# Unread matmuls between attention and experts: 23 behind the output projection instead of 15, and none instead of 5 in front of the experts' first turnings

## The diff under test

In the front half's `start`, the count of unread matmuls behind the output projection goes from 15 to 23. In the experts' half, the 5 unread matmuls in front of `turn(0, 0)` are left out.

```diff
@@ -1284,7 +1284,7 @@
                     rest(turn(b, "aT", attended, range(1, DC)))
                     for i in range(NT):
                         project_attended(b, i, (1,))
-                    for _ in range(15):
+                    for _ in range(23):
                         pe.matmul(plan[("aT", 1)].ap[:, :], ident_bf[:, :],
                                   ident_bf[:, :].unsqueeze(1).broadcast_to([P, NT, P]), start=True, stop=True)
@@ -2053,10 +2053,6 @@
-                first = opened(("nT", 0, 0))
-                for _ in range(5):
-                    pe.matmul(first.ap[:, :], keep["ident_bf"][:, :],
-                              keep["ident_bf"][:, :].unsqueeze(1).broadcast_to([P, NT, P]), start=True, stop=True)
                 turn(0, 0)
                 turn(0, 1)
                 pe.wait_ge(consts, 2)
```

## The program it belongs to

```python
# end of the selected-token attention
out = jnp.einsum('bqkh,bqkhd->bqhd', attn, v).reshape(b, nq, d)
return out @ W_out.T
...
x = _layernorm(x + _L0_xattn_ref(...))
x = _layernorm(x + _L0_ffn_ref(x, ...))
...
# start of the expert layer
n1 = _layernorm(x, ln1_w, ln1_b)
rw = _gating(n1.reshape(b * t, c), smha_sim, smha_gates, MIN_ATT).reshape(b, t, -1)
q = jnp.einsum('btc,ech,bte->bth', n1, q_proj, rw)
k = jnp.einsum('btc,ech,bte->bth', n1, k_proj, rw)
v = jnp.einsum('btc,ech,bte->bth', n1, v_proj, rw)
```

## The kernel as it stood

| what | value |
| --- | --- |
| median of 3 runs | 377.21 us (376.1 to 378.4) |
| the profiled execution, its time | 377.41 us |
| its span on the slowest core (core 1) | 375.6 us |
| spans of the 8 cores | 368.5 to 375.6 us |
| mean granted TensorE clock, core 1 | 0.891 |
| TensorE busy, core 1 | 309.3 us (82%) |
| VectorE busy, core 1 | 281.2 us (75%) |

### One profiled run, no edit

The page is one execution under the profiler, slowest core; times in us unless marked ns, Lnnn a source line. Parts: engine busy times, 40 slices in busy tenths (PEclk is TensorE's granted clock), DMA queues, the critical chain, the costliest instruction groups (busy, mean ns, idle before and its releaser), DMA issues. The chain is left out here.

```text
span 375.6 us, 5172 instructions; the slowest of 8 cores (368.5 to 375.6 us)
## 1 busy us (share of the span) xinstructions
PE 309.3 (82%) x1686; PEld 223.8 (60%) x1686; DVE 281.2 (75%) x850; ACT 158.4 (42%) x311; POOL 89.5 (24%) x103
## 2 busy tenths in 40 slices
PE   0488199789999988976999999999996595879982
PEld 0245159435656544444999945899996475735631
DVE  5199974578988874794895668887998887787572
ACT  0203136924755677504132343585755122186400
POOL 8307115270000000013157546210000202160020
PEclk9959757555999999997899999999999875899998
DMA  5714809700040400006034662300000000000000
GB/s 115 216 34 73 95 3 126 156 0 2 2 114 0 115 0 3 2 0 206 20 97 128 158 146 59 112 2 0 3 2 0 0 1 2 0 0 2 0 1 30
DMA packets 24915, 19.01 MB, mean 51 GB/s; under 512 B 6616, under 2 KB 22552, under 8 KB 24888
## 3 DMA queue, kind: packets, MB, share of 16 engines
q1 hardware_dynamic: 23336, 18.25, 21.1%
q10 hardware_dynamic: 1552, 0.42, 0.9%
HBM read 15.13 MB, written 0.26 MB: 41 GB/s over the span
## 5 line engine op out<-in xcount | busy, mean ns | idle before, releaser
L936 DVE CUSTOM_DVE_ANT_0 bank<-bank,mask 128x512 f32<-128x512 f32 x64 | 43.3, 706 | 7.3 <-PE bank L1184 7.0
L1184 PE MATMUL bank<-k_stack,q_stack 128*128 128x512 f32 x64 | 31.6, 540 | 2.2 <-DVE mx L936 2.2
L1203 PE MATMUL bank<-q_stack,k_stack 128*128 128x512 f32 x64 | 26.6, 435 | 1.3 <-ACT e L739 0.9
L959 DVE SCALAR_TENSOR_TENSOR probs<-e,cntT 128x512 f32<-128x512 f32 x30 | 20.3, 686 | 9.0 <-ACT e L739 8.9
L1978 PE MATMUL bank<-wqkv_high,e_nT_high 128*128 128x384 f32 x64 | 22.7, 355 | 0.5 <-DVE e_nT_low L1688 0.5
L1519 POOL TENSOR_TENSOR e_w_low<-room,e_w_high 128x1024 fp32r<-128x1024 f32 x8 | 19.1, 2397 | 16.4 <-ACT e_w_high L1603 16.4
L2394 POOL TENSOR_TENSOR m_rstd<-m_ve,m_neg_half 128x2 f32<-128x2 f32 (+1 forms) x9 | 7.6, 843 | 64.5 <-DVE m_ve L2550 41.9
L739 ACT ACTIVATE e<-bank 128x512 f32<-128x512 f32 x30 | 17.7, 598 | 11.9 <-PE bank L1203 11.7
L734 ACT ACTIVATE probs<-bank 128x512 f32<-128x512 f32 x34 | 20.1, 597 | 5.8 <-PE bank L1203 4.8
L575 POOL TENSOR_TENSOR rstd<-ve,neg_half 128x4 f32<-128x4 f32 x2 | 2.1, 1056 | 85.5 <-DVE ve L807 85.5
L1184 PEld LDWEIGHTS bank<-k_stack,q_stack 128*128 128x128 f32 x64 | 14.3, 232 | 13.4 <-DVE mx L936 10.2
(11 more groups left out here) (397 smaller groups left out, 861.0 us busy)
## 6 DMA issues: line engine op xcount, KB each, us to landing
room<-in_L_ffn_w_dram SPq DMA_DIRECT2D x8, 512.0 KB, 4.4
q_stack<-wqkv_high SPq DMA_DIRECT2D x12, 128.0 KB, 5.4
k_stack<-wqkv_high SPq DMA_DIRECT2D x8, 128.0 KB, 5.7
room<-in_L_ffn_k_proj_dram SPq DMA_DIRECT2D x2, 512.0 KB, 5.1
m_fw_raw<-in_L_ffn_o_proj_dram SPq DMA_DIRECT2D x1, 1024.0 KB, 6.3
m_fw_raw<-in_L_attn_w2T_dram SPq DMA_DIRECT2D x1, 1024.0 KB, 5.4
ft<-in_xT_dram SPq DMA_DIRECT2D x1, 512.0 KB, 9.5
x<-in_x_dram SPq DMA_DIRECT2D x1, 512.0 KB, 11.5
```

Source lines behind the costliest of these rows:

```text
L936: dve.tensor_tensor_reduce(f.ap[:, :], f.ap[:, :], mask[:, i, :], 1.0, TINY, ALU.add, ALU.max, mx[:, i, hd:hd + 1]).then_inc(f.read, 1)
L959: dve.scalar_tensor_tensor(out=probs[:, k % (2 * HG), :], in0=e[:, weighed_before(k) % AHEAD, :], scalar=1.0, in1=cntT[:, t, :], op0=ALU.m ...
L1184: pe.matmul(f.ap[:, :], q_stacks[g][:, hd % HG, i * P:(i + 1) * P], k_stacks[g // 2][:, hd % HG, :], start=True, stop=True).then_inc(f.ful ...
L1203: pe.matmul(f.ap[:, :], k_stacks[g // 2][:, n, t * P:(t + 1) * P], q_stacks[g][:, n, :], start=not logged, stop=True).then_inc(f.full, 1)
```

## Timing with the edit

About level: a run takes 0.46% more time than it did.

The changed kernel takes 379.58 us (median of 20 runs, 377.42 to 386.86); the kernel before took 377.5 us beside it. The ratio is 1.0046, 95% interval 1.0025 to 1.0067: a little slower, by about 1.7 us, where 1.8 us less was forecast. In some executions the cores of one die run at a lower clock and the time is some per cent longer; the ratios here leave such executions out, the medians do not.

A forecast was written before the change was run, and what follows sets the result against it. One chain was taken to set the pace: VectorE's last normalisation, then TensorE's unread matmuls and turnings up to the first projection, then TensorE. 377.2 - 1.8 (removed matmuls; clock effects nothing) = 375.4 us, 8 in 10 between 373.7 and 377.3.

The forecast's parts named there:

- The added matmuls cost nothing: Front part: the 8 added take 1.7 us, end about 169.6, before VectorE's 170.92, cutting TensorE's idle from 3.33 to about 1.6.
- The removed ones were on the path: Experts' start: the 5 unread matmuls ran ahead of the turnings, so dropping them gains 1.7 to 2.1 us.
- The clock's two effects: Turnings to first projections: full clock saves 0.4 us, an earlier fall costs up to 1 us; together taken as nothing.
- The gain reaches the end: From the first projection at 178.05 us TensorE is busy nearly without a gap, so the gain there should reach the end.
- The other side: Turnings and logits at half speed, projections at half another 3 us or more: about 378.2 us; slower by over 0.5%: 0.08.
- the middle class: Whole kernel's time within 0.5% of the kernel before, given a chance of 0.47.
- the range: Whole kernel's time between 373.7 and 377.3 us, expected 8 times in 10.

## Looking back

### Why the prediction was wrong

**The main cause of the measured outcome.** After the change TensorE's granted clock falls to one half (1.2 of 2.4 GHz) 3.5 us behind the opening of the experts' block and stays there for 13.6 us, 12.8 of them behind the start of the experts' projections; before, it was at half over the projections for 3.4 us. By the turning of the experts' query and key heads this has cost 4.3 us, more than the 2.5 us gained ahead of the projections, and the kernel is 1.8 us behind. This is shown by a variant that kept everything and put 8 unread matmuls into the 0.77 us pause in front of the first logits: the clock stayed full through the projections on all cores, and the time fell from 1.0046 times that of the kernel before to 0.9892 times (373.5 us). With the 8 in front of the turnings instead, a core with 3.4 us at half was 3.4 us ahead of one with about 10 us at half by the last expert product of the same kernel.

**The added matmuls cost nothing: right for the queue, wrong for the time.** The 23 take 5.13 us and end 1.3 us before VectorE's last normalisation; TensorE's pause goes from 3.33 to 1.61 us, as forecast. But with the 8 added and the 5 kept, the kernel took 1.0046 (1.0021 to 1.0070) of the time before, as much as with the whole change. They cost through the clock: on six cores it fell about 6.8 us behind the opening and stayed at half until 17 us.

**The removed ones were on the path: right.** 1.7 to 2.1 us were forecast at the first projection, with 0.4 more if the clock held at the opening. The turnings start 2.1 us sooner, and the clock held: the first four take 0.63 us instead of 1.06, and the first projection comes 2.5 us earlier. The forecast called the removed matmuls' starts about 0.43 us apart; its own terms give 0.415, and its product uses 0.42, so nothing hangs on it.

**The clock's two effects were taken as nothing together: this step failed.** The prediction set a saving of 0.4 us against up to 1 us for an earlier fall, and put both at nothing. The saving came; the loss measured 4.3 us by the turning of the heads. Two things were missed. First, the matmuls that were removed also brought the clock back: with them gone and the front part at 15, the clock falls at the opening and stays at half for 10 us on five cores and 17 us on three, instead of 3.4. Second, a fall is prolonged by what comes next. The second group of logits (16 products of one to 8 columns) sits behind only 12 matmuls of the projections; at half clock it takes 3.3 us instead of 1.7, and the clock came back only at 188.0 us, 5.6 us behind it. With that group moved behind 24 matmuls, the clock was back at about 10 us behind the opening instead of 17 on five of the six cores read, and at 7 on the sixth.

**The gain reaches the end: wrong.** TensorE is indeed busy nearly without a gap in the experts, but for 12.8 us it is busy at half clock. Behind the experts the lag grew once more, on core 0 from 2.2 to 3.8 us: the last 8 matmuls take 3.64 us at half instead of 1.99 us at full. That this follows from the shift alone is read from the rows and was not tried by itself.

**The other side was named, in part.** The forecast's strongest way to end slower was that turnings and first logits run at half and the projections stay at half for another 3 us or more, about 378.2 us. The turnings and most of the first logits ran at full; the projections and the second logits stayed at half for 9.4 us more. No working stood behind 378.2: 3 us more at half are 1.5 us at half of their length. Slower by over 0.5% was given 0.08. The ratio of 1.0046 lies just inside the middle class, but 379.6 us lies above the range, and from the opening on a profiled core needs 1.6 to 1.9% more.

Neither half of the change gains by itself: with the longer front part alone the ratio was 1.0046 (1.0021 to 1.0070), with the removal alone 1.0026 (0.9989 to 1.0063). The longer front part keeps the clock up at the opening, where half speed had cost 0.4 us in the first four turnings, and the fall comes over the projections instead, where it costs about half of its length.

The whole run differs by less (1.7 us by the ratio) than a core does from the opening on (3.3 to 3.9 us in the profiles). The time is that of the slowest of eight cores, and their openings alone vary by 5 to 7 us. The mean span of a core differs by 1.6 to 2.4 us over all executions, so the profiled pair lies further apart than the average; where the clock fell in the other executions was not profiled, and stays open.

### What to carry to other kernels

Filler (unread) matmuls are worth what the granted clock is over the next costly stretch, not over the fillers: read the clock window by window before and behind them. Here the place that paid was the pause directly in front of the thin work, the small products of the logits (4 matmuls in 0.77 us, with no delay of the first projection), and not the place where the engine idled longest. When a change moves the moment at which the clock falls, price it by what work stands there, about half of the stretch's length where TensorE sets the pace, and look whether a group of tiny matmuls follows that may prolong it. A TensorE that is 100% busy can still be at half speed, so "bound by TensorE, the gain will reach the end" needs the clock column beside it.

### What the runs showed of the hardware

- The clock can fall behind a stretch in which TensorE looks busy. In the kernel before TensorE is busy 1.92 of 2.85 us over the first logits (175.20 to 178.05) and the clock still falls right behind them, to 0.52. The Trainium skill, page "TensorE: Matmul & The Clock Gate", Part 1, says that a monitor of how busy the array has been sets a gate with two levels, half and full; the trace agrees on the levels, 0.50 and 1.00 in nearly every stretch; two cores of one profile stood at 0.81.
- Dense work does not bring the clock back at once. In the changed kernel 12 projections' matmuls at half (4.0 us), 3.3 us of logits and 5.6 us of projections pass before it is back at 188.0 us.
- In one kernel the level can change at the same point of the work on every core. In the changed kernel all eight cores lose the clock 3.1 to 3.5 us behind the opening and have it back 16.7 to 17.2 us behind it, though their openings lie 5 us apart.
- A small change of place decides. With 4 or 8 matmuls in front of the logits all eight cores kept the clock, with 8 in front of the turnings, 0.9 us earlier, none did, and with 5 there and 23 ahead two of eight did.
- In other kernels the cores fall into groups: with the front part at 15 and none behind, five needed 203.8 to 204.7 us and three 207.0 to 207.1 from the same opening, with half-speed stretches of about 10 and 17 us.
